# First two up products ahead of the last turn of o, flags read early, w1 split one group sooner, two pieces one slot later

## The chip, the core and the metric

The kernel runs on one core of a Trainium2 chip. The metric is the device time of one execution in microseconds (us). Three timed runs of the kernel before gave 559.77, 560.36 and 560.36 us, so the median is 560.36 us.

## What is computed

Two blocks, for a batch of 2, 1024 tokens and 288 features. The first turns each token in a 64-dimensional subspace; it is over long before the stretches that matter here. The second is a transformer layer with 16 heads of 18 features:

```python
xn = _ln(x) * (1 + sc_msa[:, None, :]) + sh_msa[:, None, :]
q, k, v = split_heads(xn @ w_qkv + b_qkv)
q, k = _ln(q, g_q), _ln(k, g_k)
attn = softmax(einsum('bhqd,bhkd->bhqk', q, k) * HD ** -0.5)
o = heads_together(einsum('bhqk,bhkd->bhqd', attn, v)) @ w_proj + b_proj
x = x + g_msa[:, None, :] * o
xn2 = _ln(x) * (1 + sc_mlp[:, None, :]) + sh_mlp[:, None, :]
x = x + g_mlp[:, None, :] * (gelu(xn2 @ w1 + b1) @ w2 + b2)
```

## The kernel before, in words

Each engine (PE, ACT, DVE, POOL, SP) has its own program, executed in the order in which it is written; semaphores tie them together. Three stages follow each other.

**Stage A** (to about 180 us) makes q, k and v of the 16 tiles of 128 tokens.

**Stage B** (about 179 to 419 us) is attention in 8 groups of 4 heads. A group has 32 units; for each, `scores` (L1223, matmuls at L1235) writes q times k into one of three slots of PSUM, and `exp_unit` on ACT (L897, L902) takes its exponential. `weigh_v` (L1240, matmuls at L1249) weighs v with two units at a time into bank PV; there are 16 of them in a group, called w = 0 to 15 here. PE goes through 16 slots v of a group: two `scores`, then `weigh_v` of two slots before, then at most one further piece. `weigh_v` of w = 0 and w = 8 may only start once DVE has copied the bank (`read_output`, L1642, copy at L1646). Pieces are: `turn_o` (L1254, four transposes at L1257 of the outputs of the group before), `turn_qk` (transposes of the next group's operands), and in the last group the six pieces of `FIRST_PIECES` (L96). These prepare the first two token tiles of stage C: `turn_row` (L1263, L1264) and `project` (L1270, L1271). They and the transposes of `turn_o` use bank CHAIN, and DVE answers each (`first_operands`, `first_residual`, `first_splits`).

DVE's order in a group is that of `group_b` (L1657). Ahead of its `read_operands` of the next group and between them it is idle for some microseconds. In the seventh group (g = 6) it splits w1 and w2 into high and low halves (`split_mlp`, L1700) in one piece at the end of the group, behind `where(dve, False, ...)`.

**The branch.** A flag in memory says whether the exponentials can do without a shift, which is so for these inputs. `where` (L406) waits for it, loads it into a register (`value_load`) and branches. PE does so at L1360, behind the last `turn_o` of stage B and ahead of the first up product; the body that is jumped over there redoes attention row by row.

**Stage C** (from about 419 us) is the layer's second half in 8 chunks of 256 tokens, bound by the order in `chunk_c` (L1406): nine up products `c_up` (L1380, matmuls at L1387 and L1388), each followed on ACT by gelu (L941) and a cast (L944), and on DVE by the low half (L1851), then the down products `c_down` (L1398). Between the up products PE turns and projects the next chunk's rows (`c_turn_o`, `c_project`). ACT's copy of a turned row is at L923. The gelu needs another function table than the exponential; the table is loaded ahead of the first gelu (L941).

Of the kernel before, what the change touches and what calls it, by code (L numbers as in the profile page):

```python
# [21 lines left out]
ALU = mybir.AluOpType  # L22
ACT = mybir.ActivationFunctionType
# [12 lines left out]
GROUPS = B * NH // HG  # L36
# [18 lines left out]
REM = H - 2 * P128  # L55
# [3 lines left out]
W_SCALE = 64.0  # L59
# [33 lines left out]
T_PIECES = {5: (0, 0), 7: (0, 1), 9: (1, 0), 11: (1, 1)}  # L93


FIRST_PIECES = {4: ("turn_o", 0), 6: ("turn_o", 1), 8: ("project", 0), 9: ("project", 1), 11: ("turn_x", 0), 13: ("turn_x", 1)}  # L96


SPLIT_BESIDE = {9: (0,), 10: (1,), 11: (2,), 12: (3,), 13: (4,), 14: (5,)}
# [31 lines left out]
def build(nc, x, x_t, cond_t, P, P_t, W_fold, b_fold, w_mod, b_mod_cols, b_mod, w_qkv, b_qkv, g_q, g_k,  # L131
          w_proj, b_proj, w1, b1_cols, w2, b2, out):
    with ExitStack() as ctx:
# [27 lines left out]
        eps_head = sb("eps_head", [P128, 1])  # L161
        sqrt_out = sb("sqrt_out", [P128, 1])
# [53 lines left out]
        w1_sb = qk_mem[:, 0:3 * MLP].rearrange("p (c n) -> p c n", c=3)  # L216
        w2_sb = qk_mem[:, half_qk:half_qk + FF * H].rearrange("p (m n) -> p m n", m=FF)
        w1_h = arena2[:, 6144:7872].bitcast(F16).rearrange("p (c n) -> p c n", c=3)
# [184 lines left out]
            for n in range(NT):  # L403
                step(n, n % 2, {d: (n + d) // TILES if n + d < NT else None for d in range(6)})

        def where(eng, shifted, body):  # L406

            eng.wait_ge(flag_ready, 4)
            ok = eng.value_load(unshifted_ok[0:1, 0:1], min_val=0, max_val=1)
            with eng.If(ok < 1 if shifted else ok > 0):  # L410
                body()

        def where_shifted(eng, body):
            where(eng, True, body)

        def head_rows(eng, of_head, of_tile):

            with eng.Fori(0, GROUPS) as g:
                with eng.Fori(0, HG) as h:
                    of_head(g, h, HG * g + h)  # L420
                    with eng.Fori(0, TILES) as t:
                        of_tile(g, h, t, (HG * g + h) * TILES + t)
# [339 lines left out]
        def _(act):  # L762
# [150 lines left out]
                               bias=row_shift, accum_out=row_den).then_inc(row_exp, 1)  # L913

            where_shifted(act, lambda: head_rows(act, lambda g, h, m: None, row_tile_act))


            def c_turn_o(n, j):
# [36 lines left out]
        def _(pe):  # L955
# [298 lines left out]
            def turn_o(g, i):  # L1254
                pe.wait_ge(oacc_ready, 2 * g + 1 + i)
                for t in range(4 * i, 4 * i + 4):
                    mm = pe.transpose(ps[:, CHAIN, P128 * (t % 4):P128 * (t % 4) + P128], o_acc[:, P128 * t:P128 * t + P128],  # L1257
                                      ident[:, :])
                mm.then_inc(oT_psum, 1)
# [26 lines left out]
                ins.then_inc(s.turned, 1)  # L1286

            pe.wait_ge(qkn_ready, 2 * NT - 2)
            for a in range(2):
                turn_qk(0, 1, a, 2 + a)  # L1290
            for g in range(GROUPS):
# [32 lines left out]
                        turn_o(g, 0)  # L1324
            for w in range(16 - PV_LAG, 16):
                weigh_v(GROUPS - 1, w)
            pe.wait_ge(o_ready, 2 * GROUPS - 1)
            turn_o(GROUPS - 1, 1)
            pe.wait_ge(exp_done, 32 * GROUPS)


            def row_head_pe(g, h, m):
# [18 lines left out]
                mm.then_inc(row_o, 1)  # L1351

            def row_attention():
                pe.wait_ge(o_ready, 2 * GROUPS)
                head_rows(pe, row_head_pe, row_tile_pe)
                for v in FIRST_PIECES:
                    first_piece(*FIRST_PIECES[v], redo)
                pe.wait_ge(redo.vector, len(FIRST_STEPS))

            where_shifted(pe, row_attention)  # L1360


            def c_turn_o(n, j):
                banks = C_BANKS[j]
# [15 lines left out]
            def c_up(c_no, n0, m):  # L1380
                wait(pe, xsplit_ready, n0)
                if m >= 3:
                    pe.wait_ge(h_ready, FF * c_no + m - 2)
                to, cols = ps[:, 3 + m % 3, 0:CH], slice(P128 * m, P128 * m + P128)
                for c in range(2):
                    for i, (w, xs) in enumerate(((w1_h, xn2_h), (w1_h, xn2_l), (w1_l, xn2_h))):
                        pe.matmul(to, w[:, c, cols], xs[:, c, :], start=(c == i == 0), stop=False)  # L1387
                pe.matmul(to, w1_h[0:PARTS * REM, 2, cols], xn2_h[0:PARTS * REM, 2, :], start=False, stop=True).then_inc(h_psum, 1)  # L1388
# [11 lines left out]
                if ms.stop == FF:  # L1400
                    mm.then_inc(y_psum, 1)

            pe.wait_ge(w_split, 6)
            pe.wait_ge(first.vector, len(FIRST_STEPS))

            def chunk_c(c_no, n0, b, b_next):  # L1406
                for m in range(FF):
                    c_up(c_no, n0, m)
                    if b_next is not None:
                        if m == 0:  # L1410
                            c_turn_o(n0 + 2, 0)
                        if m == 2:
                            c_turn_o(n0 + 3, 1)
                        if m == 5:
                            c_project(n0 + 2, 0)
                        if m == 7:
                            c_project(n0 + 3, 1)
                c_down(c_no, 0, range(7))
                if b_next is not None:
                    c_turn_x(n0 + 2, 0)  # L1420
                c_down(c_no, 0, range(7, FF))
                if b_next is not None:
                    c_turn_x(n0 + 3, 1)
                c_down(c_no, 1, range(FF))
# [5 lines left out]
        def _(dve):  # L1430
# [166 lines left out]
            def read_operands(g, h, a, bank):  # L1597
                dve.wait_ge(t_psum, 2 * HP * g + 2 * h + a + 1)
                src = ps[:, bank, :].bitcast(F16)
                if a == 0:  # L1600
                    dve.tensor_scalar(qk_op[:, 1 - g % 2, 0, h, :], src, q_factor[:, :], None, ALU.mult).then_inc(op_ready, 1)
                else:
                    dve.tensor_copy(qk_op[:, 1 - g % 2, 1, h, :], src).then_inc(op_ready, 1)  # L1603
# [53 lines left out]
            def group_b(g):  # L1657
                if g > 0:
                    read_output(g - 1, 1)
                    divide_output(g - 1, 0)  # L1660
                if g + 1 < GROUPS:
                    split_qk(g + 1)
                if g > 0:
                    divide_output(g - 1, 1)
                if g == 0:
                    split_proj()
                if g + 1 < GROUPS:
                    for a in range(2):
                        read_operands(g + 1, 0, a, CHAIN)
                if g + 1 == GROUPS:  # L1670
                    dve.wait_ge(s_ready, 32 * g)
                    first_operands(first)
                    first_residual(first, 0)
                read_output(g, 0)
                if g + 1 < GROUPS:
                    for a in range(2):
                        read_operands(g + 1, 1, a, CHAIN)
                else:
                    first_residual(first, 1)
                    first_splits(first)  # L1680
                if g + 2 == GROUPS:
                    dve.wait_ge(vop_ready, GROUPS)
                    where(dve, False, split_mlp)

            def split_proj():

# [10 lines left out]
                dve.scalar_tensor_tensor(out=wp_l, in0=w_proj_sb[:, 0:2, :], scalar=W_SCALE, in1=wp_h[:, 0:2, :],  # L1697
                                         op0=ALU.mult, op1=ALU.subtract).then_inc(wproj_split, 1)

            def split_mlp():  # L1700

                low = slice(REM, 2 * REM)
                dve.wait_ge(w1_loaded, 16 * (1 + PARTS))
                dve.wait_ge(rows_ready, 2 + B)
                dve.tensor_scalar(w1_h[0:PARTS * REM, 2, :], w1_sb[0:PARTS * REM, 2, :], W_SCALE, None, ALU.mult).then_inc(w_half, 1)
                dve.tensor_scalar(w1_h[:, 0:2, :], w1_sb[:, 0:2, :], W_SCALE, None, ALU.mult).then_inc(w_half, 1)
                dve.wait_ge(w_half, 2)
                dve.scalar_tensor_tensor(out=w1_h[low, 2, :], in0=w1_sb[low, 2, :], scalar=W_SCALE, in1=w1_h[low, 2, :],
                                         op0=ALU.mult, op1=ALU.subtract).then_inc(w_split, 1)
                for c in range(2):  # L1710
                    dve.scalar_tensor_tensor(out=w1_l[:, c, :], in0=w1_sb[:, c, :], scalar=W_SCALE, in1=w1_h[:, c, :],
                                             op0=ALU.mult, op1=ALU.subtract).then_inc(w_split, 1)
                dve.wait_ge(w2_loaded, 16)
                dve.tensor_scalar(w2_h, w2_sb, W_SCALE, None, ALU.mult).then_inc(w_half, 1)
                dve.wait_ge(w_half, 3)
                for ms in (slice(0, 3), slice(3, 6), slice(6, 9)):
                    dve.scalar_tensor_tensor(out=w2_l[:, ms, :], in0=w2_sb[:, ms, :], scalar=W_SCALE, in1=w2_h[:, ms, :],
                                             op0=ALU.mult, op1=ALU.subtract).then_inc(w_split, 1)
# [53 lines left out]

            dve.wait_ge(kg_ready, NT)
            dve.wait_ge(gate_loaded, 16 * 4)
            for g in range(GROUPS):
                group_b(g)
            divide_output(GROUPS - 1, 0)
# [28 lines left out]
            def row_attention():  # L1806
                head_rows(dve, row_head_dve, row_tile_dve)
                first_operands(redo)
                for j in range(2):
                    first_residual(redo, j)  # L1810
                first_splits(redo)
                split_mlp()

            where_shifted(dve, row_attention)


            def c_gate(n, j, b, uses):
# [125 lines left out]
```

## Time and profile before

| | |
|---|---|
| median of the timed runs | 560.36 us |
| the profiled execution's own time | 561.45 us |
| its span, first to last instruction | 559.7 us |
| PE busy | 535.6 us (96%) |
| ACT busy | 385.9 us (69%) |
| DVE busy | 319.4 us (57%) |
| granted PE clock, mean | 0.994 |

The profiled execution took 1.75 us more than its span. A share of busy time is a mean over three stages: in most of stage B ACT has no idle time, in stage C PE has almost none. What the change is worth is read at the two places it touches: the last two groups of stage B, and the few microseconds between the last `weigh_v` and the run of up products.

### The profile page before, as it was taken

The page shows a single profiled execution, that of the slowest core. Times are in us where ns is not written, and L with a number is a line of the kernel's source. Part 1 is how long each engine was busy: PE and PEld are TensorE (multiplying, and loading weights), DVE is VectorE, ACT ScalarE, POOL GpSimd, SP SyncE. Part 2 cuts the span into 40 slices and gives each one's busy share as a digit, 9 for nine tenths or more (in the row PEclk, how much of TensorE's full clock was granted, in tenths as well). Part 3 has the DMA queues.
Part 4 walks back from the last instruction along what each step waited for, and adds up shares of the span by engine and source line. Part 5 has one row for each costly group of instructions (what it writes and reads, how often), then busy time and mean ns, then how long its engine had stood idle before and what let it go on. Part 6 is the DMA issues. An engine that isn't in the chain of part 4 may idle for free.

```text
span 559.7 us, 11978 instructions
## 1 busy us (share of the span) xinstructions
PE 535.6 (96%) x4372; PEld 290.7 (52%) x4372; DVE 319.4 (57%) x1101; ACT 385.9 (69%) x660; POOL 167.6 (30%) x344
## 2 busy tenths in 40 slices
PE   4999999999998999999999999998999999999997
PEld 3667886566665222222222222221227887888886
DVE  3787886448898713131313232328365778777783
ACT  1002200358876999999999999999976655756553
POOL 5616350247785500000000000001024534554420
PEclk9999999999999899999999999999998999999999
DMA  8939001820000000030000000030000000000000
GB/s 175 219 101 287 6 6 6 32 41 2 2 2 0 2 1 2 1 115 3 2 1 0 1 2 1 1 96 2 0 1 3 23 21 12 15 19 22 23 22 22
DMA packets 10662, 18.09 MB, mean 32 GB/s; under 512 B 2154, under 2 KB 8747, under 8 KB 10316
## 3 DMA queue, kind: packets, MB, share of 16 engines
q1 hardware_dynamic: 10604, 17.32, 14.1%
q8 instruction: 36, 0.59, 0.5%
q14 instruction: 22, 0.18, 0.1%
HBM read 14.29 MB, written 2.36 MB: 30 GB/s over the span
## 4 chain that ended last, share of the span: by engine, by line
PE 38%; ACT 29%; issue 16%; DVE 13%; POOL 2%; DMA 0%; ACTq 0%; SPq 0%; POOLq 0%; DVEq 0%
ACT arena L902 22%; PE ps L1249 4%; PE ps L984 4%; PE ps L1387 3%; PE ps L970 3%; PE ps L1235 3%; PE ps L1162 3%; PE ps L1398 3%; ACT arena L941 3%; PE ps L1012 2%; PE ps L986 2%; ACT arena L944 2%; PE ps L1091 1%; DVE arena L1846 1%; PE ps L997 1%
## 5 line engine op out<-in xcount | busy, mean ns | idle before, releaser
L902 ACT ACTIVATE arena<-ps 128x1024 f32<-128x1024 f32 x256 | 235.4, 1275 | 1.8 <-PE ps L1235 1.6
L1249 PE MATMUL ps<-arena,v_op 128*32 128x512 f32 x1024 | 137.0, 608 | 1.2 <-ACT arena L902 1.2
L1235 PE MATMUL ps<-arena 64*128 64x512 f16 x512 | 84.7, 386 | 5.4 <-DVE qkn L1579 0.7
L1235 PEld LDWEIGHTS ps<-arena 64*128 64x128 f16 x512 | 20.4, 93 | 93.7 <-ACT arena L902 86.0
L1387 PE MATMUL ps<-arena 128*128 128x256 f16 x432 | 58.5, 276 | 1.4 <-issue 0.9
L1398 PE MATMUL ps<-arena 128*128 128x288 f16 x288 | 56.5, 286 | 0.0
L656 POOL COPY v_op<-v_all 128x576 f32 (+1 forms) x8 | 5.4, 671 | 166.2 <-PE ps L1249 166.2
L1646 DVE COPY o_acc<-ps 128x512 f32<-128x512 f32 x16 | 11.0, 690 | 77.0 <-PE ps L1249 77.0
L1851 DVE TENSOR_TENSOR arena<-arena 128x256 f16<-128x256 f32 x72 | 38.7, 559 | 25.5 <-ACT arena L944 24.9
L941 ACT ACTIVATE arena<-ps,b_sb 128x256 f32<-128x256 f32 x72 | 33.4, 464 | 28.7 <-PE ps L1388 28.6
L1387 PEld LDWEIGHTS ps<-arena 128*128 128x128 f16 x432 | 42.0, 99 | 9.6 <-DVE arena L1847 2.7
L1162 PE MATMUL ps<-arena 128*128 128x288 f16 x192 | 43.6, 293 | 0.7 <-POOL arena L634 0.7
L1249 PEld LDWEIGHTS ps<-arena,v_op 128*32 128x32 f32 x1024 | 20.2, 108 | 41.6 <-issue 37.3
L1398 PE MATMUL ps<-v_all,arena 128*128 128x288 f16 x144 | 41.2, 286 | 0.0
L1603 DVE COPY arena<-ps 128x1024 f16<-128x1024 f16 x16 | 11.0, 690 | 40.0 <-PE ps L1169 40.0
L970 PE MATMUL ps<-z_row,arena 64*64 64x64 f32 x126 | 28.0, 324 | 4.4 <-DVE arena L1458 4.1
L1398 PEld LDWEIGHTS ps<-arena 128*128 128x128 f16 x288 | 28.2, 98 | 6.7
L944 ACT ACTIVATE arena<-arena 128x256 f16<-128x256 f32 x72 | 30.0, 417 | 2.3
L1162 PE MATMUL ps<-wqkv_low,arena 128*128 128x288 f16 x96 | 28.0, 292 | 0.0
L984 PEld LDWEIGHTS ps<-arena 64*64 64x64 f32 x126 | 18.3, 204 | 17.0 <-DVE arena L1478 13.1
L1169 PEld LDWEIGHTS ps<-ident,arena 128*128 128x128 f16 x256 | 14.4, 97 | 24.2 <-issue 24.1
L932 ACT ACTIVATE arena<-ps,mod_cols 128x128 f32<-128x128 f32 (+1 forms) x42 | 15.5, 452 | 16.2 <-PE ps L1264 16.2
(242 smaller groups left out, 968.7 us busy)
## 6 DMA issues: line engine op xcount, KB each, us to landing
arena<-in_W_fold SPq DMA_DIRECT2D x1, 2304.0 KB, 17.8
x_sb<-in_x SPq DMA_DIRECT2D x2, 1152.0 KB, 10.8
out<-arena SPq DMA_DIRECT2D x16, 144.0 KB, 1.8
arena<-in_w_mod SPq DMA_DIRECT2D x1, 1944.0 KB, 26.5
qkn<-in_w SPq DMA_DIRECT2D x1, 1296.0 KB, 6.3
qkn<-in_x_t SPq DMA_DIRECT2D x1, 1152.0 KB, 7.8
v_all<-in_x_t SPq DMA_DIRECT2D x1, 1152.0 KB, 7.8
qkn<-in_w SPq DMA_DIRECT2D x1, 1152.0 KB, 5.6
```

Of the source, the lines that this page charges most:

```text
L902: act.activation(prob[:, u % 8, :], ps[:, slot:slot + 2, :].rearrange("p a q -> p (a q)"), ACT.Exp, scale=HD ** -0.5).then_inc(exp_done, 1)
L932: ins = act.activation(xn2T[0:rows, c, P128 * j:P128 * j + P128], ps[0:rows, banks[2], P128 * c:P128 * c + P128], ACT.Identity, scale=mod_ ...
L941: act.activation(hid[:, m, :], ps[:, 3 + m % 3, 0:CH], ACT.Gelu_apprx_tanh, scale=1.0 / W_SCALE, bias=b1_sb[:, m:m + 1]).then_inc(h_ready, 1)
L944: act.activation(hid_h[:, m, :], hid[:, m, :], ACT.Copy).then_inc(hh_ready, 1)
L970: pe.matmul(Z[0:D, k + 1:k + 1 + D], z_col, z_row[:, k + 1:k + 1 + D], start=False, stop=False, skip_group_check=True).then_inc(z_ready, 1)
L984: pe.matmul(M[0:D, k + 1:D], cols, rows[:, k + 1:D], start=False, stop=False, skip_group_check=True).then_inc(m_ready, 1)
L1162: pe.matmul(to, xs[:, j, c, :], w[:, c, cols], start=(c == i == 0), stop=False)
L1235: mm = pe.matmul(ps[:, 2 * (n % SLOTS) + e, :], qk_op[rows, 1 - g % 2, 1, h, P128 * kt:P128 * kt + P128], qk_op[rows, 1 - g % 2, 0, h, 512 ...
L1249: mm = pe.matmul(ps[32 * h:32 * h + 32, PV, :], v_op[:, g % 2, kt, h, :], prob[:, (2 * w + h // 2) % 8, 512 * (h % 2):512 * (h % 2) + 512] ...
L1387: pe.matmul(to, w[:, c, cols], xs[:, c, :], start=(c == i == 0), stop=False)
L1398: mm = pe.matmul(ps[:, 6 + j, 0:H], h[:, m, tokens], w[:, m, :], start=(m == i == 0), stop=(m == FF - 1 and i == 2))
L1851: dve.tensor_tensor(hid_l[:, m, :], hid[:, m, :], hid_h[:, m, :], ALU.subtract).then_inc(hl_ready, 1)
```

## The change

Five edits in one:

- The last `turn_o` of stage B is moved behind two up products (`first_ups`: m = 0 and 1 of chunk 0) which `chunk_c` no longer issues there. Both now stand in a branch of their own (`go_on`), taken when the flag is good; the other branch follows.
- PE and DVE load the flag once, ahead of stage B's loop over groups; later branches only compare the register. DVE's second branch, at the end of stage B, uses it too.
- ACT issues a gelu of one column with no wait of its own right behind its branch at the end of stage B.
- `split_mlp` is cut up: the two high parts and three low parts of w1 go into the sixth group (g = 5), each in a gap of DVE's order; only w2's part stays at the end of g = 6.
- Of `FIRST_PIECES`, the last three go one slot later: project 1 from v = 9 to 10, turn_x 0 from 11 to 12, turn_x 1 from 13 to 14.

```diff
-FIRST_PIECES = {4: ("turn_o", 0), 6: ("turn_o", 1), 8: ("project", 0), 9: ("project", 1), 11: ("turn_x", 0), 13: ("turn_x", 1)}
+FIRST_PIECES = {4: ("turn_o", 0), 6: ("turn_o", 1), 8: ("project", 0), 10: ("project", 1), 12: ("turn_x", 0), 14: ("turn_x", 1)}
...
-        def where(eng, shifted, body):
+        def flag_of(eng):
             eng.wait_ge(flag_ready, 4)
-            ok = eng.value_load(unshifted_ok[0:1, 0:1], min_val=0, max_val=1)
+            return eng.value_load(unshifted_ok[0:1, 0:1], min_val=0, max_val=1)
+
+        def where(eng, ok, shifted, body):
             with eng.If(ok < 1 if shifted else ok > 0):
                 body()
...
             where_shifted(act, lambda: head_rows(act, lambda g, h, m: None, row_tile_act))
+            act.activation(sqrt_out[:, :], eps_head[:, :], ACT.Gelu_apprx_tanh)
...
             pe.wait_ge(qkn_ready, 2 * NT - 2)
+            pe_ok = flag_of(pe)
             for a in range(2):
                 turn_qk(0, 1, a, 2 + a)
...
-            pe.wait_ge(o_ready, 2 * GROUPS - 1)
-            turn_o(GROUPS - 1, 1)
-            pe.wait_ge(exp_done, 32 * GROUPS)
+            def last_turn():
+                pe.wait_ge(o_ready, 2 * GROUPS - 1)
+                turn_o(GROUPS - 1, 1)
+
+            def first_ups(s):
+                pe.wait_ge(w_split, 6)
+                pe.wait_ge(s.vector, len(FIRST_STEPS))
+                for m in range(2):
+                    c_up(0, 0, m)
+
+            def go_on():
+                first_ups(first)
+                last_turn()
...
-            where_shifted(pe, row_attention)
-            pe.wait_ge(w_split, 6)
-            pe.wait_ge(first.vector, len(FIRST_STEPS))
+            where(pe, pe_ok, False, go_on)
+            where(pe, pe_ok, True, row_attention)
             def chunk_c(c_no, n0, b, b_next):
                 for m in range(FF):
-                    c_up(c_no, n0, m)
+                    if c_no > 0 or m >= 2:
+                        c_up(c_no, n0, m)
...
+                if g + 3 == GROUPS:
+                    where(dve, dve_ok, False, lambda: w1_high())
                 if g + 1 < GROUPS:
                     for a in range(2):
                         read_operands(g + 1, 0, a, CHAIN)
+                        if g + 3 == GROUPS:
+                            where(dve, dve_ok, False, lambda: w1_low(a))
...
+                if g + 3 == GROUPS:
+                    where(dve, dve_ok, False, lambda: w1_low(2))
                 if g + 2 == GROUPS:
-                    dve.wait_ge(vop_ready, GROUPS)
-                    where(dve, False, split_mlp)
+                    where(dve, dve_ok, False, split_w2)
...
             dve.wait_ge(kg_ready, NT)
             dve.wait_ge(gate_loaded, 16 * 4)
+            dve_ok = flag_of(dve)
             for g in range(GROUPS):
                 group_b(g)
```

## Rows read from the trace of the kernel before

**Rows 1.** Busy time by engine in two equal stretches, last group's first.

```profile
core 0: us, PE busy (x) PEld busy (x) DVE busy (x) ACT busy (x) POOL busy (x), PEclk, DMA share, GB/s
390.58:418.45 27.87, 27.87 (x214) 7.46 (x214) 13.85 (x41) 25.14 (x27) 2.73 (x8) 1.00 0.00 1
361.25:389.12 27.87, 27.36 (x224) 7.41 (x222) 15.46 (x20) 27.87 (x31) 1.46 (x5) 1.00 0.16 49
```

**Rows 2.** Timeline of DVE, end of g = 6: split of w1, then bank copy.

```profile
379.32 0.76 DVE L1705 TENSOR_SCALAR arena<-qkn 96x1152 f16<-96x1152 f32 x1 [0.82 <-issue]
380.00 1.35 DVE L1706 TENSOR_SCALAR arena<-qkn 128x2304 f16<-128x2304 f32 x1
...
389.75 0.68 DVE L1646 COPY o_acc<-ps 128x512 f32<-128x512 f32 x1
```

**Rows 3.** Timeline of DVE, the same copy one group before.

```profile
358.95 0.69 DVE L1646 COPY o_acc<-ps 128x512 f32<-128x512 f32 x1 [9.79 <-PE ps L1249]
```

**Rows 4.** Timeline of PE at the same place of two groups, g = 6 first.

```profile
358.82 0.66 PE L1257 MATMUL ps<-ident,o_acc 128*128 128x128 f32 x4
...
359.94 1.07 PE L1249 MATMUL ps<-arena,v_op 128*32 128x512 f32 x8
...
388.15 0.66 PE L1257 MATMUL ps<-ident,o_acc 128*128 128x128 f32 x4
...
390.58 1.06 PE L1249 MATMUL ps<-arena,v_op 128*32 128x512 f32 x8 [1.23 <-ACT arena L902]
```

**Rows 5.** Timeline of the last group, slots v = 9 to 11.

```profile
403.82 1.06 PE L1249 MATMUL ps<-arena,v_op 128*32 128x512 f32 x8
...
404.82 0.91 PE L1270 MATMUL ps<-arena 128*128 128x288 f16 x6
...
404.97 0.67 DVE L1646 COPY o_acc<-ps 128x512 f32<-128x512 f32 x1
...
406.32 1.06 PE L1249 MATMUL ps<-arena,v_op 128*32 128x512 f32 x8
...
407.85 1.07 PE L1249 MATMUL ps<-arena,v_op 128*32 128x512 f32 x8
```

**Rows 6.** Timeline from stage B into stage C, all engines.

```profile
416.53 1.92 PE L1249 MATMUL ps<-arena,v_op 128*32 128x512 f32 x16
...
418.52 0.69 DVE L1646 COPY o_acc<-ps 128x512 f32<-128x512 f32 x1 [1.13 <-PE ps L1249]
...
419.36 0.63 PE L1257 MATMUL ps<-ident,o_acc 128*128 128x128 f32 x4 [0.91 <-DVE o_acc L1646]
...
420.88 1.28 PE L1387 MATMUL ps<-arena 128*128 128x256 f16 x6 [0.90 <-issue]
...
422.45 1.28 ACT L941 ACT_TABLE_LOAD   x1 [5.13 <-PE ps L1388]
...
424.58 0.53 ACT L923 ACTIVATE arena<-ps 128x256 f32<-128x256 f32 x2
...
425.25 0.41 PE L1263 MATMUL ps<-ident,arena 128*128 128x128 f32 x2
...
425.61 0.82 PE L1387 MATMUL ps<-arena 128*128 128x256 f16 x6
...
426.37 0.82 PE L1387 MATMUL ps<-arena 128*128 128x256 f16 x6
```

**Rows 7.** Busy time and granted clock (eighth field, PEclk) in two single microseconds.

```profile
389.00:390.00 1.00, 0.35 (x4) 0.00 (x0) 1.00 (x2) 1.00 (x2) 0.00 (x0) 1.00 0.00 0
...
422.00:423.00 1.00, 1.00 (x6) 0.89 (x5) 0.00 (x0) 0.55 (x1) 0.00 (x0) 0.50 0.03 8
```

**Rows 8.** Timeline of PE in chunk 0, first turn of xn.

```profile
434.81 0.20 PEld L1263 LDWEIGHTS ps<-ident,xn_c 128*128 128x128 f32 x2 [0.44 <-DVE xn_c L1770]
```

**Rows 9.** Timeline of PE at the start of stage B.

```profile
181.40 1.35 PE L1235 MATMUL ps<-arena 64*128 64x512 f16 x6 [0.73 <-DVE qkn L1579]
```

**Rows 10.** Page, DMA issues: a small load, its size, and us to landing.

```profile
P_top<-in_P SPq DMA_DIRECT2D x1, 16.0 KB, 2.1
```

More of the change, by code:

```diff
@@ L413, in where_shifted @@
         def where_shifted(eng, body):
-            where(eng, True, body)
+            where(eng, flag_of(eng), True, body)
         def head_rows(eng, of_head, of_tile):
@@ L1353, in row_attention @@
             def row_attention():
+                last_turn()
+                pe.wait_ge(exp_done, 32 * GROUPS)
                 pe.wait_ge(o_ready, 2 * GROUPS)
@@ L1357, in row_attention @@
                     first_piece(*FIRST_PIECES[v], redo)
-                pe.wait_ge(redo.vector, len(FIRST_STEPS))
-            where_shifted(pe, row_attention)
+                first_ups(redo)
             def c_turn_o(n, j):
@@ L1698, in split_proj, with w1_high @@
                                          op0=ALU.mult, op1=ALU.subtract).then_inc(wproj_split, 1)
-            def split_mlp():
-                low = slice(REM, 2 * REM)
+            def w1_high():
                 dve.wait_ge(w1_loaded, 16 * (1 + PARTS))
@@ L1706, in split_mlp, with w1_low, split_w2 @@
                 dve.tensor_scalar(w1_h[:, 0:2, :], w1_sb[:, 0:2, :], W_SCALE, None, ALU.mult).then_inc(w_half, 1)
[L1707 to L1711, printed above, removed]
-                                             op0=ALU.mult, op1=ALU.subtract).then_inc(w_split, 1)
+            def w1_low(i):
+                low = slice(REM, 2 * REM)
+                if i == 0:
+                    dve.wait_ge(w_half, 2)
+                    dve.scalar_tensor_tensor(out=w1_h[low, 2, :], in0=w1_sb[low, 2, :], scalar=W_SCALE, in1=w1_h[low, 2, :],
+                                             op0=ALU.mult, op1=ALU.subtract).then_inc(w_split, 1)
+                else:
+                    dve.scalar_tensor_tensor(out=w1_l[:, i - 1, :], in0=w1_sb[:, i - 1, :], scalar=W_SCALE, in1=w1_h[:, i - 1, :],
+                                             op0=ALU.mult, op1=ALU.subtract).then_inc(w_split, 1)
+            def split_w2():
+                dve.wait_ge(vop_ready, GROUPS)
                 dve.wait_ge(w2_loaded, 16)
@@ L1811, in row_attention @@
                 first_splits(redo)
-                split_mlp()
-            where_shifted(dve, row_attention)
+                w1_high()
+                for i in range(3):
+                    w1_low(i)
+                split_w2()
+            where(dve, dve_ok, True, row_attention)
             def c_gate(n, j, b, uses):
```

## The prediction, made before the changed kernel was run

> **What bounds the kernel now.** I read the busy time by stretch first. In the stretch of 27.87 us that ends one group earlier ACT has no idle time at all and PE a little; in the last group's stretch it is the other way round: PE is busy for all 27.87 us, ACT only for 25.14 [rows 1]. So up to g = 6 the exponentials set the pace, and from 390.58 to 418.45 us every microsecond taken from PE is one taken from the end. What lies ahead of 390.58 is the second view, the timeline of DVE beside that of PE. One group earlier the bank copy starts at 358.95 [rows 3] and the first `weigh_v` of the group 1.12 us after the turn ahead of it (358.82 to 359.94) [rows 4]. In the last group the same copy starts at 389.75, because DVE is still at the split of w1 and w2 that began at 379.32 [rows 2], and `weigh_v` comes 2.43 us after the turn (388.15 to 390.58) [rows 4]. The row names ACT as releaser, but ACT was long past; it is the copy, which ends at 389.75 + 0.68 = 390.43. The third view is the border of the stages: between the last `weigh_v` and the run of up products PE waits for the copy, turns o, then stands 0.90 us that the profile puts down to no one ("issue"), and starts its up products [rows 6] at a granted clock of 0.50, the lower of the two levels (1.2 GHz) [rows 7].
>
> **The change, term by term** (minus is time saved).
>
> *A, w1 split in g = 5.* The new end of DVE's work in g = 6 is w2's part alone, some 4.5 us of the 10.4 between 379.32 and 389.75 [rows 2] (my estimate: it has four instructions, one like the 1.35 us of L1706 and three of about 1 us), so it is done near 384 and the copy can start when PE ends the bank, at 388.28 (358.95 plus the 0.13 by which it follows the turn's start at 358.82) [rows 3, 4]. `weigh_v` then starts at 388.15 + 1.12 = 389.27 instead of 390.58: **-1.31**. It reaches the end since PE has no idle time behind it [rows 1]; ACT must not take over as the bound, and has 27.87 - 25.14 = 2.7 us to spare, more than 1.31. The moved work (three gaps, at most 2.2 us of work in one) lands where DVE has slack: it is busy 15.46 of 27.87 us in a group, splits included, with gaps up to 9.79 us [rows 1, 3]. If that cover were gone, `read_operands` would come late and PE's `turn_qk` with it. Bounds 0 to -1.35.
>
> *B, pieces one slot later.* In slot 9 project 1 now stands between the end of w = 7 (404.82) and w = 8 (406.32). It covers the bank copy, 404.97 to 405.64 [rows 5]. A slot without a piece takes 407.85 - 406.32 = 1.53 us, of which `weigh_v` is 404.82 - 403.82 = 1.00 and the two scores 0.53 [rows 5]. With project 1 gone to slot 10, w = 8 would be wanted 0.53 us after w = 7 ends, but the copy ends 405.64 - 404.82 = 0.82 after, and the matmul follows a copy by 0.15 (390.43 to 390.58). So PE stalls 0.82 + 0.15 - 0.53: **+0.44**, where it had no wait. What the later slot buys, a gap of ACT, is worth nothing while PE is the bound. The later turns of x still end before the first up product wants them: turn_x 1 ends two slots ahead. Bounds 0.2 to 0.5.
>
> *C, the border.* From the start of the last two `weigh_v` (416.53) to up product 3 (425.61) it takes 9.08 us [rows 6]. New, by rows: two `weigh_v` 2.00; two up products at the full clock 2 x 0.76 (425.61 to 426.37) = 1.52; turn of o 1.12 - 0.53 = 0.59; turn_row 425.61 - 425.25 = 0.36; up product 2 0.76; turn_row 0.36 [rows 4 to 6]. That is 5.6. The copy of o (0.69) is hidden under the up products, which take 1.5. Three things are unknown. The jump in front of `go_on` and the one over `row_attention` replace one wait, load and jump that took 0.90 on PE and 0.82 on DVE [rows 2, 6]; the load is gone, so each lies between 0 and 0.9. I take 0.1 for the first, as PE still has matmuls queued, and 0.4 for the second, as only 0.6 us of transposes cover it; both are nearer to nothing because the memory access is the part that was removed. The wait for ACT's copy ahead of the second turn_row I take as 0.1 (it is 425.25 - 425.11 now). The table load (1.28 us) stands today between the first up product and the first gelu [rows 6]. With no wait of its own it starts about 1.5 us before the last `weigh_v` ends, as ACT's last exponential must be over by the time the last `weigh_v` begins, and is done before the first up product is; if it were not, the copy at L923 would be 1.28 later and PE would wait some 0.35. Sum 5.6 + 0.6 = 6.2: **-2.9**, some 1.5 of it the half clock (the first six matmuls of an up product are busy 1.28 us at 420.88 and 0.82 at 425.61, and the second up product and two turns pay likewise) [rows 6]. That the clock stays up I take from a gap of 1.23 us in front of 390.58 in which it stayed at 1.00 [rows 4, 7]; it fell after the copy's wait and the 0.90 together, with 0.6 us of work in between. Bounds -1.5 (both jumps at 0.9) to -3.4.
>
> *D, behind it.* ACT and DVE run ahead in chunk 0 without the table load's lag, and PE's wait of 0.44 for xn [rows 8] shrinks: **-0.2** (0 to -0.4). The waits in later chunks repeat and stay.
>
> *E, the flag at the start.* PE's load now stands ahead of the transposes on which the second pair of operands waits; behind them DVE's work and then the scores of unit 2 are released in a chain without slack (181.40, after 0.73 of waiting for DVE) [rows 9]. Ahead of it seven matmuls are queued that cover part of it. It costs 0 to 0.9, I take **+0.2**, nearer to nothing for that cover. What DVE's load delays is its split for g = 1; that is wanted 6 us later, and the DMA of the bias that SP has queued behind it is wanted in g = 7 only.
>
> *No cost.* The gelu of one column and the register comparisons on DVE lie beside idle time. POOL's and SP's orders are unchanged.
>
> A rule of the Trainium skill that speaks of C: "Advanced Engine Details and Errata", Control Flow Timing, puts a compare-and-branch at about 0.11 us; two of them would make C about -3.1 instead of -2.9. No row here times a branch alone.
>
> Sum: -1.31 + 0.44 - 2.9 - 0.2 + 0.2 = -3.8 against the profiled execution's 561.45. I round to -3.7 and set it against the median of the runs, 560.36, which is 1.1 below that one: **556.7**.
>
> **The rivals.**
>
> *1. The jumps cost what the whole branch cost.* For it: the 0.90 on PE and 0.82 on DVE are nearly equal although the two wait for different things, so a fixed cost of the jump could be in both; against: DVE's was without a jump over anything. Then two stretches of 0.9 us stand around the up products and the turn, the clock falls as today, and 6.2 - 0.5 + 1.8 + about 1.0 of slow clock make 8.5, so C is -0.6 and the sum -0.6 - 1.31 + 0.44 + 0.2 = -1.3: 559.1.
>
> *2. The last group does not give A back* (another wait takes its place, for instance the divide of the turned o, or the exponentials). For it: ACT was the bound until g = 6 and its slack is only 2.7 us over a whole group; against: one group earlier the same stretch runs 1.12 us from turn to `weigh_v` at the exponentials' pace. Sum -3.7 + 1.3 = -2.4: 558.0.
>
> *3. Instructions have to be fetched behind the jumps: slower.* PE's new branches stand just where it has to be gapless, and the code jumped over has grown by the last turn and two up products. A small load takes 2.1 us [rows 10]. If each of the two jumps waits that long, C is 5.6 + 0.1 + 4.2 + about 1.7 of slow clock = 11.6 against 9.08, +2.5, and with A, B and E the sum +1.8: 562.2. It decides against the kernel when the two jumps together cost over about 3.5 us. Against it: today's jump over the same body, load included, took only 0.90 [rows 6]. The Trainium skill states the mechanism ("Runtime: NRT & Kernel Launch", Instruction fetch mechanics): a taken branch out of the window that has been fetched waits for a DMA. By that rule today's jump stayed inside the window, and whether the new one does no row shows.
>
> *4. Nothing is undone but E is dear:* a full 0.9 at the start of stage B: 557.4. It is inside the forecast's own range.
>
> **How the numbers follow.** Forecast (with rival 4) 0.68, rival 2 0.12, rival 1 0.14, rival 3 0.06. Low end: all terms at their better bounds, -1.35 + 0.2 - 3.4 - 0.4 = -4.9, 555.4; I take 555.6. High end: rival 1 and the poor bounds reach 559.2. About 0.2% (1.1 us) is what a measurement of this kernel can tell from no change, so "faster" ends at 559.24. Rival 1 lies on that border and is split: faster 0.68 + 0.12 + 0.06 = 0.86; same 0.08 + 0.01; slower 0.05.
>
> **What would show it.** A: the bank copy of g = 7 starts within 0.2 us of the turn's start, `weigh_v` 1.1 us after it. B: a wait of 0.4 us in front of w = 8 of the last group, put down to the copy. C: the first up product follows the last `weigh_v` within 0.2 us, the table load ends ahead of it, the clock stays at 1.00 and up product 3 starts 6.2 us after the last two `weigh_v`. D: less than 0.44 in front of the first turn of xn. E: scores of unit 2 later than 181.40 by up to 0.9. Wrong would be a clock of 0.50 in the first up products, or idle time of over 0.9 us behind either jump.

## The result and the profile after

The changed kernel takes 555.68 us in the median of four runs (555.47 to 556.56), the kernel before 560.07 us (559.43 to 560.36). The ratio is 0.992, with a 95% interval of 0.9902 to 0.9939: 4.4 us less, where 3.7 were forecast (556.7). It is the side that was forecast, but at the very end of the range, whose low end was 555.6.

The two profiles differ by more than the times: spans of 559.7 and 553.8 us, 5.9 apart. So I cut each profile at the same five events: the first exponential, the turn of o in group 8, the first `weigh_v` of that group, the start of the last two, and up product 3 of chunk 0. The first column is the start of the first exponential, each further one the distance from the event before, in us. The last one is good to 0.05 us only, as spans are given in tenths.

| kernel, execution | first exponential | to the turn | to `weigh_v` 0 | to the last two | to up 3 | to the end |
|---|---|---|---|---|---|---|
| before | 180.15 | 208.00 | 2.43 | 25.95 | 9.08 | 134.09 |
| before, again | 179.44 | 207.73 | 2.44 | 25.95 | 8.51 | 134.13 |
| changed | 178.98 | 207.72 | 1.13 | 26.39 | 5.42 | 134.16 |
| changed, again | 178.92 | 207.72 | 1.13 | 26.39 | 5.42 | 134.42 |
| changed, third | 180.57 | 209.36 | 1.12 | 26.39 | 5.42 | 134.44 |

The last four columns are where the change sits. From the turn to the end they sum to 171.55 and 171.03 before and to 167.10, 167.36 and 167.37 after: 4.0 us less on the mean. The first two columns vary by up to 1.65 us each between executions of one and the same kernel. The 5.9 us are 4.45 from the turn on and 1.45 from ahead of it.

The timeline of DVE and PE at the bank copy of the last group, changed kernel (start, duration, engine, line; the idle time before in brackets). They answer to [rows 2] and [rows 4]:

```profile
386.84 0.69 DVE L1663 COPY o_acc<-ps 128x512 f32<-128x512 f32 x1 [5.12 <-PE ps L1253]
...
386.70 0.66 PE L1261 MATMUL ps<-ident,o_acc 128*128 128x128 f32 x4
...
387.83 1.06 PE L1253 MATMUL ps<-arena,v_op 128*32 128x512 f32 x8
```

DVE has been waiting for 5.12 us when the bank is full, so the copy starts 0.14 after the turn, and `weigh_v` 1.13 after it, as one group earlier.

Slots 9 and 10 of the last group, answering to [rows 5]:

```profile
402.08 0.60 PE L1239 MATMUL ps<-arena 64*128 64x512 f16 x4
403.05 1.06 PE L1253 MATMUL ps<-arena,v_op 128*32 128x512 f32 x8 [0.37 <-ACT arena L905]
404.05 0.91 PE L1274 MATMUL ps<-arena 128*128 128x288 f16 x6
...
402.23 0.68 DVE L1663 COPY o_acc<-ps 128x512 f32<-128x512 f32 x1
```

The wait is put down to ACT, but it ends 0.14 after DVE's copy (402.91). From 402.08 it is 0.97 to `weigh_v`, where 0.53 is the pace.

The border between the stages, answering to [rows 6], and two stretches of the view by windows, answering to [rows 7] (the eighth field is the granted clock):

```profile
414.22 1.92 PE L1253 MATMUL ps<-arena,v_op 128*32 128x512 f32 x16
...
414.74 1.28 ACT L919 ACT_TABLE_LOAD   x1
...
416.08 0.83 PE L1403 MATMUL ps<-arena 128*128 128x256 f16 x6
416.21 0.69 DVE L1663 COPY o_acc<-ps 128x512 f32<-128x512 f32 x1 [1.08 <-PE ps L1253]
...
417.63 0.60 PE L1261 MATMUL ps<-ident,o_acc 128*128 128x128 f32 x4
...
418.06 0.38 PE L1267 MATMUL ps<-ident,arena 128*128 128x128 f32 x2
...
418.39 0.82 PE L1403 MATMUL ps<-arena 128*128 128x256 f16 x6
...
419.28 0.41 PE L1267 MATMUL ps<-ident,arena 128*128 128x128 f32 x2
...
419.64 0.82 PE L1403 MATMUL ps<-arena 128*128 128x256 f16 x6
```

```profile
386.50:388.00 1.50, 1.50 (x16) 0.69 (x16) 1.12 (x3) 1.50 (x3) 0.00 (x0) 1.00 0.00 0
416.00:418.00 2.00, 2.00 (x22) 1.77 (x19) 0.69 (x1) 1.08 (x4) 1.54 (x2) 1.00 0.00 0
```

The two gaps of 0.9 us are gone, neither jump leaves a gap between matmuls, the table is loaded under the last `weigh_v`, and the clock stays at 1.00.

### The profile page after: what moved, and what is told of

Same layout as the page of the kernel before. It is cut to its first block, busy times and chain, and to the rows that moved or that the text cites. A ratio compares the mean times of both kernels' runs of the same rounds, so it can differ in the third digit from the quotient of the medians.

```text
span 553.8 us, 11980 instructions
## 1 busy us (share of the span) xinstructions
PE 531.6 (96%) x4372; PEld 289.2 (52%) x4372; DVE 318.1 (57%) x1101; ACT 385.6 (70%) x661; POOL 169.3 (31%) x344
## 4 chain that ended last, share of the span: by engine, by line
PE 36%; ACT 31%; issue 16%; DVE 13%; POOL 2%; DMA 0%; ACTq 0%; SPq 0%; POOLq 0%; DVEq 0%
ACT arena L905 24%; PE ps L988 4%; PE ps L1403 3%; PE ps L974 3%; PE ps L1253 3%; PE ps L1414 3%; PE ps L1166 2%; ACT arena L945 2%; PE ps L1239 2%; PE ps L1016 2%; PE ps L990 2%; ACT arena L948 2%; PE ps L1095 1%; DVE arena L1880 1%; PE ps L1001 1%
## 5 line engine op out<-in xcount | busy, mean ns | idle before, releaser
L1403 PE MATMUL ps<-arena 128*128 128x256 f16 x432 | 57.2, 272 | 0.5
```

## The experiments

**What lies ahead of the change.** Both kernels were run again with a profile.

> The kernel before, profiled again. Theory 1: its first exponential starts anywhere between 179 and 180.2 us, according to where in the first qkv matmuls the clock is granted, so the 1.45 us by which the changed kernel's profile led at the start of the last group is a matter of the execution. Theory 2: it starts at 180.15 again within 0.1 us.

> The changed kernel once more, in five rounds. Theory 1 (the gain is 1.31 from the earlier bank copy, -0.44 from the slot, 3.66 at the border and 0.2 behind it): 4.7 us under the kernel before in the median, and the same four local distances in the profile. Theory 2 (1.2 us or more of the gain comes ahead of stage B, through the change): the first exponential again starts near 179.0 us instead of 180.15, and the gain is 5.9.

> The changed kernel beside the two above, on the same chip: 4.4 us under the kernel before by its times. By the profile 5.42 us at the border again; the first exponential anywhere from 178.9 to 180.5 us.

The kernel before now starts its first exponential at 179.44 and not at 180.15, the changed kernel at 178.92 and at 180.57. The second execution of the changed kernel alone could not have decided it: its 178.92 is what theory 2 expected, and only its gain in the times, 4.4 and not 5.9 us, spoke against. The third one, at 180.57, settles it. Theory 1 holds: the lead ahead of group 8 belongs to the execution. Where it comes from is seen in the first qkv matmuls. The timeline of PE at the same moment of the two first profiles, before and then changed:

```profile
118.50 0.45 PE L1163 MATMUL ps<-arena 98*128 98x288 f16 x1
118.74 0.45 PE L1162 MATMUL ps<-arena 128*128 128x288 f16 x1
```

```profile
118.42 0.29 PE L1167 MATMUL ps<-arena 98*128 98x288 f16 x1
118.54 0.29 PE L1166 MATMUL ps<-arena 128*128 128x288 f16 x1
```

The same matmuls follow each other at 0.24 us in one and 0.12 in the other. Both began at half pace at 117.1 to 117.2; one left it by 118.2, the other after 120. In all five profiles of the table the first exponential comes the later, the longer this half pace lasts. The Trainium skill ("TensorE: Matmul & The Clock Gate", Part 1) says that the matmul at which the clock rises differs from run to run; the pace of these matmuls does the same, with 1.2 us between two executions. That it is the clock is inferred from the pace, as the profile's granted clock reads 1.00 from 117 to 120 us in both. After 182 us there is a second place that differs, and there the granted clock shows it. In the third profile of the changed kernel PE falls to the lower level, and 1.64 us are lost up to the turn (209.36 in place of 207.72). The first profile of the kernel before fell there too (granted clock 0.54 from 182 to 184 us) and lost 0.27 (208.00 in place of 207.73), so the fall needs no part of the change. View by windows, changed kernel, third execution:

```profile
182.00:184.00 2.00, 1.33 (x8) 0.20 (x4) 0.00 (x0) 2.00 (x3) 2.00 (x3) 0.72 0.00 0
184.00:186.00 2.00, 2.00 (x12) 0.32 (x12) 1.99 (x3) 2.00 (x3) 1.84 (x2) 0.50 0.05 12
186.00:188.00 2.00, 2.00 (x12) 0.22 (x10) 2.00 (x3) 1.64 (x3) 1.92 (x3) 0.50 0.00 0
```

In the times of these two series the changed kernel gave 555.69 us (ratio 0.9926, 0.9909 to 0.9944) and 556.75 us (0.9933, 0.9912 to 0.9955) against 560.08 and 560.41 us: 4.4 and 3.7 us less.

**The slots of the pieces (term B).**

```diff
-FIRST_PIECES = {... 10: ("project", 1), 12: ("turn_x", 0), 14: ("turn_x", 1)}
+FIRST_PIECES = {... 9: ("project", 1), 11: ("turn_x", 0), 13: ("turn_x", 1)}
```

> The changed kernel with the old slots for the pieces of the last group (project 1 at v = 9, turn_x at 11 and 13). Theory 1: project 1 covers the bank copy again, the wait of 0.37 us ahead of the ninth weigh_v is gone, nothing takes its place, and the border is reached 0.44 us sooner: 0.4 to 0.5 us faster than the changed kernel. Rival (the later slots were needed once the bank copy came early): the turn of xn at v = 11 or 13 waits for DVE or ACT becomes the bound, and the time is the same or up to 0.5 us longer.

> The changed kernel with the old slots once more, to tell 0.44 us in the times: theory 0.4 to 0.5 us under the changed kernel in the median of all rounds of both; rival: no difference. The distance from the turn in group 8 to the last two weigh_v is 27.08 again in place of 27.52.

From the first `weigh_v` to the last two it takes 25.96 and 25.97 us, as in the kernel before, against 26.39 in the changed kernel. PE's timeline with the old slots:

```profile
403.04 0.91 PE L1274 MATMUL ps<-arena 128*128 128x288 f16 x6
...
404.54 1.04 PE L1253 MATMUL ps<-arena,v_op 128*32 128x512 f32 x5
```

The `weigh_v` has no wait in front of it; project 1 is over the copy, and no other wait of PE appears in its place. So the later slot costs 0.43 us on the path. The times don't tell it: 556.24 us (0.9928, 0.9912 to 0.9944) and 555.79 us (0.9915, 0.9897 to 0.9933). The median of all 12 runs is 555.94, that of the changed kernel's 16 is 555.95. With up to 1.6 us of movement ahead of group 8, 0.4 us stays open in the times; it is shown in the profile alone.

**The split of w1 (term A).**

```diff
-                if g + 3 == GROUPS:
-                    where(dve, dve_ok, False, lambda: w1_high())
... (the three calls of w1_low go likewise)
                 if g + 2 == GROUPS:
-                    where(dve, dve_ok, False, split_w2)
+                    where(dve, dve_ok, False, split_all)
```

> The changed kernel with all of the split of w1 and w2 back at the end of g = 6. Theory 1: the bank copy starts 1.3 us less the saved load (0.8) late, that is about 0.5 to 0.7 us late, and the time is 0.4 to 0.7 us longer than the changed kernel, for the flag's load of 0.8 us on DVE is gone from that place whatever is moved. Rival (the exponentials are the bound there): no difference.

The turn starts at 388.55 in this profile. Timeline of DVE and PE:

```profile
389.35 0.68 DVE L1663 COPY o_acc<-ps 128x512 f32<-128x512 f32 x1
...
390.18 1.07 PE L1253 MATMUL ps<-arena,v_op 128*32 128x512 f32 x8 [0.44 <-DVE o_acc L1663]
```

`weigh_v` comes 1.63 after the turn: 0.50 more than in the changed kernel, 0.80 less than in the kernel before. So with the flag's load gone from that place on DVE 0.80 of term A is there, and the moved work brings the other 0.50. The split holds in this order only: in the changed kernel DVE waits 5.12 us at that copy, so the moved work alone should have brought all of term A, load or no load. That was not run. The time was 556.76 us (0.9939, 0.9921 to 0.9958), against 555.69 of the changed kernel beside it. That is 1.07 more, but in this profile the first exponential comes at 180.47 and the turn 208.08 later, so the times tell only the direction; the 0.50 is read from the profile.

**The border, part by part (term C).** Five edits of the changed kernel: PE's load of the flag right ahead of the two branches (e3); turn, jump, up products in the order of before with the flag loaded early (e4); no gelu of one column (e5); six more branches behind the up products and the turn (e6); e4 with the load behind the turn, too (e7). In e4 and e7 the body that is jumped over changes to match. Each was executed once with a profile, at 556.52, 556.74, 556.57, 557.32 and 558.79 us in this order; single times tell nothing beside the 1.65 us above, so the distances in the profile are compared.

```diff
# e3
+            pe_ok = flag_of(pe)
             where(pe, pe_ok, False, go_on)
# e4 (e7: pe_ok = flag_of(pe) behind last_turn())
-            where(pe, pe_ok, False, go_on)
+            last_turn()
             where(pe, pe_ok, True, row_attention)
+            first_ups(first)
# e5
-            act.activation(sqrt_out[:, :], eps_head[:, :], ACT.Gelu_apprx_tanh)
# e6
             where(pe, pe_ok, False, go_on)
+            for _ in range(6):
+                where(pe, pe_ok, True, lambda: pe.wait_ge(w_split, 6))
```

> The changed kernel with PE's load of the flag put back to the border, ahead of both branches. Theory 1 (the load is what cost 0.9 us, a jump nothing that shows): 0.8 to 1.4 us without matmuls between the last weigh_v and the first up product, and none behind the last turn; the clock stays at its upper level. Rival (the jump costs it, and is hidden by queued work): no gap appears.

> The changed kernel with the order of before at the border: last turn of o, the jump over the row attention, then the two up products; the flag stays loaded early. Theory 1: PE waits 0.9 us for the bank copy as before, but the 0.90 us behind the turn shrinks to under 0.2; with one gap in place of two the clock stays at its upper level, and from the last two weigh_v to up product 3 it takes 5.42 + 0.9 + 0.1 = 6.4 us. Rival (the jump had a share): 0.4 to 0.9 us behind the turn, the clock falls to 0.50, and it takes 8 us or more.

> The changed kernel without the gelu of one column. Theory 1: the table load of 1.28 us stands behind the first up product again, the copy of the turned row comes 0.9 us later (it has some slack now), and PE waits 0.3 to 0.8 us ahead of the second turned row; 5.8 to 6.2 us from the last two weigh_v to up product 3. Rival (the up products cover it): 5.42 us.

> The changed kernel with six more branches on the register, each over one wait, behind the up products and the last turn. Theory 1: a jump takes PE's sequencer about 0.1 us, six take 0.6, and the 0.6 us of transposes queued ahead cover most of it: 0 to 0.5 us without matmuls. Rival (a jump costs 0.3 us or more, and one is only hidden): 1.2 us or more.

> The changed kernel with the order of before at the border (turn, branch, up products) and PE's load of the flag put back behind the turn; the other parts stay. Theory (the load costs 0.9 us where only the turn is queued ahead of it, and nothing where a whole weigh_v is): 0.8 to 1.0 us behind the turn, so 7.4 us from the last two weigh_v to up product 3 if the clock stays at its upper level, 8.1 to 8.9 if it falls. Rival (with the load behind, the jump alone makes the gap): 6.5 us as with the flag loaded early.

| kernel | last two `weigh_v` to up 0 | to up 3 |
|---|---|---|
| changed | 1.86 | 5.42 |
| e3, load at the border | 1.85 | 5.41 |
| e4, turn first | 3.39 | 6.49 |
| e7, turn first, load behind it | 4.25 | 7.35 |
| before, again (clock up) | 4.35 | 8.51 |
| before (clock down) | 4.35 | 9.08 |
| e5, no early gelu | 1.85 | 6.02 |
| e6, six more jumps | 1.86 | 6.53 |

e4, e5 and e7 came out as their theories said (6.4, 5.8 to 6.2 and 7.4 us). e3 first, as my theory fell there: I expected 0.8 to 1.4 us of gap, and there is none.

```profile
415.23 1.92 PE L1253 MATMUL ps<-arena,v_op 128*32 128x512 f32 x16
...
417.08 0.83 PE L1402 MATMUL ps<-arena 128*128 128x256 f16 x6
```

Wait, load and jump are worked off while two whole `weigh_v` run. e7 gives the price where only the turn is queued ahead (PE's timeline), and e4 shows that it is the load's and not the jump's:

```profile
418.38 0.63 PE L1261 MATMUL ps<-ident,o_acc 128*128 128x128 f32 x4 [0.91 <-DVE o_acc L1663]
419.80 0.81 PE L1401 MATMUL ps<-arena 128*128 128x256 f16 x6 [0.79 <-issue]
```

```profile
417.22 0.63 PE L1261 MATMUL ps<-ident,o_acc 128*128 128x128 f32 x4 [0.90 <-DVE o_acc L1663]
417.78 0.81 PE L1402 MATMUL ps<-arena 128*128 128x256 f16 x6
```

With the flag in a register the up product follows the turn after 0.56 us, with no gap; with the load between, after 1.42. So 0.86 is the load beyond what the turn covers. A jump is not free either: in e6 six more cost 1.11 us up to up product 3, 0.89 of it as a gap. That lies between my theory (0 to 0.5) and the rival (1.2 or more).

```profile
416.65 0.69 DVE L1665 COPY o_acc<-ps 128x512 f32<-128x512 f32 x1 [1.08 <-PE ps L1253]
...
418.07 0.60 PE L1261 MATMUL ps<-ident,o_acc 128*128 128x128 f32 x4
419.56 0.44 PE L1267 MATMUL ps<-ident,arena 128*128 128x128 f32 x2 [0.89 <-issue]
```

The turned row comes 1.49 us after the turn (418.07 to 419.56), in the changed kernel 0.43 (417.63 to 418.06): six jumps put it off by 1.06, so each takes at least about 0.18. PE can pass the wait ahead of the turn only when DVE's copy ends, at 416.65 + 0.69 = 417.34 in this profile; from there to 419.56 it worked off the turn and seven jumps, so each takes at most 2.22 / 7 = 0.32 (an estimate from these rows). The Trainium skill's figure of about 0.11 us for a compare-and-branch ("Advanced Engine Details and Errata", Control Flow Timing) is below this; the measurement decides. Each of these jumps goes over a wait, and they stand in a row; what of that makes them dearer no run here shows.

The table load: e5, and the kernel before in its second execution. Its clock stayed up at the border (granted clock 1.00 from 419 to 425 us), and the load's cost came into the open there. View by windows of the kernel before, first and second execution (eighth field):

```profile
421.00:425.00 4.00, 4.00 (x23) 3.12 (x22) 0.30 (x1) 2.50 (x6) 0.00 (x0) 0.57 0.03 6
```

```profile
421.00:425.00 4.00, 2.99 (x28) 2.48 (x26) 1.01 (x2) 3.89 (x9) 1.28 (x3) 1.00 0.01 2
```

PE and ACT, e5 first:

```profile
417.54 1.28 ACT L944 ACT_TABLE_LOAD   x1 [2.38 <-PE ps L1403]
...
420.34 0.41 PE L1266 MATMUL ps<-ident,arena 128*128 128x128 f32 x2 [0.57 <-ACT arena L926]
```

```profile
420.92 1.28 ACT L941 ACT_TABLE_LOAD   x1 [4.57 <-PE ps L1388]
...
423.71 0.41 PE L1263 MATMUL ps<-ident,arena 128*128 128x128 f32 x2 [1.01 <-ACT arena L923]
```

In the first execution, with the clock down, PE was slow enough for the copy to be nearly in time: it ends at 424.58 + 0.53 = 425.11 and the turn starts at 425.25 [rows 6]. Half clock and table load cover each other: clock up saves 9.08 - 8.51 = 0.57 while the load stays. The ladder from 5.42 to 9.08 is thus: order of turn and up products 1.07, load behind the turn 0.86, table load and the rest 1.16, clock 0.57. The last two steps are differences to another kernel (which also has old slots and late w1), the first two are single edits.

**A version that beats both.** In the changed kernel PE's weight loads wait in every chunk for DVE's split of the next x, because DVE takes the result of the chunk's first tile first. Together with the old slots I put the splits ahead (all chunks but the last).

```diff
             if b_next is not None:
                 for j in range(2):
                     c_normalise(n0 + 2 + j, j)
-            c_result(n0, 0, b, c_no)
             if b_next is not None:
                 for j in range(2):
                     split_x(n0 + 2 + j, j)
+            c_result(n0, 0, b, c_no)
```

> A version meant to beat both: the old slots for the pieces of the last group, and in every chunk but the last DVE splits the next chunk's x before it takes the result of the first tile, not after. Theory: PE's seven waits of 0.4 us for that split (L1881, 2.7 us in all) go, with the slot 0.44: 3.0 us faster than the changed kernel, near 552.7. Rival (the result of the first tile is wanted early by POOL and the next chunk): the waits come back elsewhere, and the time is the same or longer.

It takes 553.65 us (553.17 to 553.90), ratio to the kernel before 0.9874 (0.9854 to 0.9893); beside it the kernel with old slots alone took 555.79 and the changed kernel 556.75. The view of waits of PE's weight loads in stage C (engine, line, releaser: us in total, times, longest), changed kernel in its third execution and then this one:

```profile
PEld ps L1267 <- DVE xn_c L1800: 3.3, 7, 0.7
PEld ps L1403 <- DVE arena L1881: 2.7, 7, 0.4
```

```profile
PEld ps L1267 <- DVE xn_c L1800: 3.2, 7, 0.7
```

The seven waits for the split are gone, and those for xn are as they were: 3.2 here, 3.3 and 3.2 in the third and second execution of the changed kernel, 2.9 in its first. Nothing came back elsewhere, so the rival is not borne out. Still, up product 3 to the end is 132.64 us, only 1.5 to 1.8 less than in the changed kernel: with 0.43 for the slots 1.9 to 2.2, not the 3.0 expected. The reason is the price that I had put on a wait. It is a wait of the weight load, and the matmuls lose less by it (last down product and first up product of the next chunk, first execution of the changed kernel and then this one):

```profile
433.49 0.29 PE L1414 MATMUL ps<-arena 128*128 128x288 f16 x1
433.85 0.83 PE L1403 MATMUL ps<-arena 128*128 128x256 f16 x6
```

```profile
433.40 0.29 PE L1414 MATMUL ps<-arena 128*128 128x288 f16 x1
433.52 0.82 PE L1403 MATMUL ps<-arena 128*128 128x256 f16 x6
```

The up product follows after 0.36 us with the wait and after 0.12 without: 0.24 each, 1.7 in all for seven, where the seven waits are 2.7. The time from one chunk's first turn of xn to the next one's is shorter by the same amount, 16.93 in place of 17.17 us.

## Why the prediction was right or wrong

**Right in direction and in what bounds.** Stage B's last group was bound by PE, and what was saved there (A) or lost (B) reached the end.

**A: as forecast.** -1.31 forecast; 2.43 to 1.13 is -1.30. What I had not said is that two of the edits work on it: the missing load alone brings 0.80 (e2). Rival 2 did not come: ACT did not take over.

**B: as forecast.** +0.44 forecast, 25.95 to 26.39 is +0.44, and e1 takes it back. It ran as worked out, from the copy's end and the slot's pace.

**C: this step failed, in its size.** The border was to take 6.2 us and took 5.42: -3.66 against the 9.08 of before, where -2.9 was forecast with a better bound of -3.4 (against the execution with the clock up it is -3.09). The term that was mis-sized is the price of the two jumps, 0.1 and 0.4: they cost nothing on the path. The turned row follows the last turn after 0.43 us (417.63 to 418.06). I had counted only the 0.6 us of transposes as cover for the second jump. But the copy on which the turn waits ends at 416.21 + 0.69 = 416.90, and PE is at the up products until 417.63, so PE's program can be 0.7 us ahead of its matmuls there, which is cover enough for a jump of 0.18 to 0.32 us. In e3 even the load is covered, ahead of the up products. Two smaller terms were too dear as well: two `weigh_v`, put at 2.00, take 1.86 up to the start of the next matmul, and the turn of o, put at 0.59, takes 0.43. The wait for ACT's copy ahead of the second turned row, put at 0.1, came (418.39 to 419.28 is 0.89, where an up product alone takes 0.76). And I gave some 1.5 us to the half clock, where the runs give 0.57 beyond what the table load would have held back anyway; this did not spoil the sum, since both went, but the split of it was wrong. That the load is the expensive part, and not the jump, was right (e4, e7).

**D: missed.** -0.2 forecast. Up product 3 to the end is 134.09 and 134.13 before, 134.16 to 134.44 after: 0 to +0.35. That the wait for xn in chunk 0 would shrink with ACT's lead was wrong. It was 0.44 before [rows 8] and 0.45 in the second execution; in the changed kernel it is 0.46, 0.74 and 0.74, and the 0.28 more accounts for the longer way to the end in its second and third execution. First and third:

```profile
428.86 0.20 PEld L1267 LDWEIGHTS ps<-ident,xn_c 128*128 128x128 f32 x2 [0.46 <-DVE xn_c L1800]
```

```profile
432.36 0.20 PEld L1267 LDWEIGHTS ps<-ident,xn_c 128*128 128x128 f32 x2 [0.74 <-DVE xn_c L1800]
```

**E: missed, small.** +0.2 forecast. It cost 0. PE's load stands ahead of the 16 transposes before the first scores. They follow the last qkv matmul by 0.13 us, and by 0.12 in the kernel before (178.11 to 178.23), so the queued matmuls covered all of the load:

```profile
176.93 0.29 PE L1167 MATMUL ps<-arena 98*128 98x288 f16 x1
177.06 1.06 PE L1173 MATMUL ps<-ident,arena 128*128 128x128 f16 x16
```

Behind that, the scores of unit 2 follow the first exponential by 1.25 us in both profiles (181.40 - 180.15 [rows 9] and 180.23 - 178.98), and from the first exponential to the turn it is 207.72, as in the kernel before with the clock up (207.73). DVE's load did show up: its first split starts 2.25 us after the instruction ahead of it, put down to "issue", where it waited 0.96 for POOL before; nothing that ends up on the path waits for it in that execution.

```profile
182.42 1.44 DVE L1553 CAST arena<-qkn 128x576 f16<-128x576 f32 x2 [2.25 <-issue]
```

**The sum.** With the measured terms: -1.30 + 0.44 - 3.66 + 0.07 = -4.45 between the two first profiles from the turn on, against -3.8 forecast; the times gave -4.4, -4.4 and -3.7. C alone is 0.76 off. D and E missed by about 0.2 each, in opposite directions, and cancel: that is luck. Middle and range lay too high because of the prices for the jumps. The better bounds added up to 555.4, and I had cut that to 555.6. Rival 1 (the jumps cost what the branch cost) and rival 3 (a fetch behind the jumps) are refuted by the border: no gap of any size. The mechanism that the Trainium skill states for rival 3 ("Runtime: NRT & Kernel Launch", Instruction fetch mechanics), a fetch behind a taken branch, shows in no run here.

## What to carry to other kernels

A value load or a jump on PE cost here only what was not queued ahead of it: the same load took 0.86 us behind four transposes and nothing behind two whole `weigh_v` (1.86 us), so move it behind queued work before rewriting it. Before moving a piece from one slot to another, ask what wait it was covering: here the piece hid a bank copy, and the later slot opened 0.44 us. And where two causes overlap (a slow clock and a late table load), removing one shows little; price them with the other one gone.

## What the runs showed of the hardware

- The same kernel's first exponential came between 178.92 and 180.57 us; the visible part is the moment at which the first qkv matmuls go from 0.24 to 0.12 us each, while the granted clock reads 1.00 throughout. A second place, after 182 us, gave 207.72 or 209.36 us to the turn of group 8. Both differences are larger than the 0.4 us effects of single edits, so single edits were read from distances within a profile.
- Whether the clock fell at the border of the kernel before differed between executions with the same two gaps of 0.91 and 0.90 us: down in the first, up in the second.
- In this program a jump on a register took between 0.18 and 0.32 us on PE (estimated from e6), and a load of the flag 0.86 us more than a turn of o covers (e7 against e4).
- Seven waits of PE's weight loads of 0.38 us each cost its matmuls 0.24 us each.
